# Two Swin blocks on one core: variances by one matmul, ln and exp on ScalarE in PSUM, and a new order of the parts

## The chip, the cores and the metric

One core of a Trainium2 chip runs the whole kernel as one program. The metric is device time in microseconds (us) of that program, lower is better; a comparison takes the median of several executions. The profile tells, for one execution, what each engine did: PE (TensorE, matmuls), DVE (VectorE), ACT (ScalarE), POOL (GpSimd), and the queue of DMA issues on SP.

## The reference

The input is eight images of 64 channels and 64 x 64 pixels. Four layers follow each other: two attentions over all pixels, then two Swin blocks behind a first layer norm, then an adaptive blur with an instance norm. Only the Swin part is touched. Cut to its core:

```python
def layernorm(x, g, b, eps=1e-05):
    mu = x.mean(-1, keepdims=True)
    var = ((x - mu) ** 2).mean(-1, keepdims=True)
    return (x - mu) * jax.lax.rsqrt(var + eps) * g + b

t = layernorm(t, pe_g, pe_b)
for i, shift in enumerate((0, SHIFT)):
    h = layernorm(x, n1g, n1b)                      # then rolled by shift, cut into 8x8 windows
    q, k, v = split(xw @ qw + qb)                   # 8 heads of 8
    attn = softmax(q * SCALE @ k.T + bias + mask)
    x = shortcut + unwindow(attn @ v @ pw + pb)
    h2 = layernorm(x, n2g, n2b)
    x = x + gelu(h2 @ f1w + f1b) @ f2w + f2b
```

All in fp32; each norm runs over the 64 channels of a pixel.

## The kernel before

The program is `_attention0`, `_attention1`, `_swins`, `_adaptive_blur`, one behind the other. The change touches `_swins` alone, which runs from about 3720 to 5549 us of the profiled span.

**Tiling.** An image is held as 128 partitions (64 channels, for the upper and the lower half of the image) and is cut into four chunks of 512 pixels per partition. A chunk of the first block is of kind 0 here, a plain chunk: it has two norms ahead of its attention ("pe" and "norm1"). A chunk of the second, shifted block is of kind 1: it has norm1 only. There are 8 x 4 chunks of each kind, 64 in all, in runs of four that mostly alternate (`CHUNKS`). Each chunk has four quads of windows, so there are 256 quads.

**Order.** `steps()` yields, for every chunk `it`, four steps u = 0 to 3, and each engine walks the same list and picks its own parts. In a step the engines work on quad n (its transposes), n+1 (its scores and softmax) and n-1 (its products with v), and also on parts of whole chunks: a = it+1 (norms, q, k, v ahead of its attention), b = it+2 (first mean, if it is a plain chunk), c = it-1 (output projection, third norm, first layer of the MLP, gelu) and f = it-2 (second layer of the MLP, final sum). The engines' queues are strictly in order, so the text of the four `for it, u, ...` loops is the schedule, and semaphores make an instruction wait for its data. There is one loop for each of POOL, ACT, DVE and PE.

**A quad's way.** `scores` (PE, L1277) writes PSUM tile `sp`; `add_bias` (DVE, L1144) takes it to `p`; `maxima` (DVE, L1151); `subtract` (POOL, L1014); `exponentials` (ACT, L1058); `transposes` (PE, L1285) writes `sp` again, so it waits also for `add_bias` of the next quad; `transposed` (ACT, L1064) takes it to `pt`; `products` (PE, L1300); `outputs` (DVE, L1161 and L1163). The next `scores` but one waits for `transposed`, since `sp` is one buffer. `keys` (POOL, L1008) prepares the masked keys and waits for `key_query` (DVE, L1181 and L1184) once a chunk.

**A norm's way.** `mean` (PE, L1244, one matmul of 512 columns), `centre` (DVE, L1128), `squares` (ACT, L1038), `square_sums` (PE, L1250, four matmuls with 2 columns each, so variances come out turned, 128 x 8), `variance` (ACT, L1042, 8 elements), `power` (POOL, L997, to the -0.5), `spread` (PE, L1260, eight matmuls that turn the result back and spread it over the channels of the pixel), `normal` (DVE, L1132), `scaled` (ACT, L1053). The PSUM tile is `lin_a` for norms ahead of the attention and `lin_c` for the third.

**The MLP.** `hidden` (PE, L1358), `gelu` (ACT, L1075, two instructions), `second_layer` (PE, L1363), `finished` (DVE, L1171). Gelu and Exp lie in different activation tables, so a table load stands ahead of each change. `values` is on PE (L1328) and, as four instructions that add the bias, on DVE (L1191). `early(a, b)` says whether, in step u = 3, `values`, `hidden` and `gelu` go ahead of the transposes or behind them; it is true where `a` or `b` is a plain chunk.

Of the kernel before, what the change touches and what calls it, by code (L numbers as in the profile page):

```python
# [10 lines left out]
ALU = mybir.AluOpType  # L11
# [812 lines left out]
def _swins(nc, keep, x_in, w, x_mid, x_out):  # L824
# [30 lines left out]
    with ExitStack() as ctx:  # L855
# [14 lines left out]
        half_w = sb("half_w", [128, 2])  # L870
# [6 lines left out]
        minus_half = sb("minus_half", [128, 2])  # L877
        xc = sb("xc", [128, 2, CH])
        sq = sb("sq", [128, 2, CH])
        var = sb("var", [128, 2, 4, 2])  # L880
        rstd = sb("rstd", [128, 2, 4, 2])
# [36 lines left out]
        loads = [(mean_w, "mean_w"), (half_w, "half_w"), (ident, "ident"), (hmask, "hmask"), (mask, "mask")]  # L918
# [23 lines left out]
        def early(a, b):  # L942

            return a is None or kind(a) == 0 or b is not None and kind(b) == 0
# [45 lines left out]
        @block.gpsimd  # L990
        def _(e):
            e.wait_ge(w_loaded, NLOAD)
            e.wait_ge(const_done, CONSTS)

            def power(st, n):
                e.wait_ge(norms_done[st], n * 3 + 2)
                e.tensor_tensor(rstd[:, st], var[:, st], minus_half[:].unsqueeze(1).broadcast_to([128, 4, 2]), ALU.pow)\  # L997
                    .then_inc(rs_done[st], 1)

            def keys(n):  # L1000

                m = n // NQ
                if n % NQ == 0:
                    e.wait_ge(qk_done, m * 2 + 1)
                if n >= 2:
                    e.wait_ge(s_done, n - 1)
                w0 = n % NQ * 2
                e.tensor_tensor(kb[:, n % 2], k[:, m % 2, w0:w0 + 2].unsqueeze(2).broadcast_to([128, 2, 4, WT]),  # L1008
                                hmask4[:].unsqueeze(1).unsqueeze(3).broadcast_to([128, 2, 4, WT]), ALU.mult)\
                    .then_inc(kb_done, 1)  # L1010

            def subtract(n):
                e.wait_ge(soft_done, n * 2 + 2)
                e.tensor_tensor(p[:, n % 2].rearrange("p (h m) -> p h m", m=WT), p[:, n % 2].rearrange("p (h m) -> p h m", m=WT),  # L1014
                                nmx[:, n % 2].unsqueeze(2).broadcast_to([128, 16, WT]), ALU.add).then_inc(less_done, 1)

            for it, u, a, b, c, f in steps():
                n = it * NQ + u
                if u != 2 and quad(n + 2):
                    keys(n + 2)  # L1020
                if u == 0 and a is not None and kind(a) == 0:
                    power(0, NORM[a])
                if quad(n + 1):
                    subtract(n + 1)
                if u == 1 and a is not None:
                    power(0, last_norm(a))
                if u == 2 and c is not None:
                    power(1, c)
                if u == 2 and quad(n + 2):
                    keys(n + 2)  # L1030

        @block.scalar
        def _(e):
            e.wait_ge(w_loaded, NLOAD)
# [5 lines left out]
            def variance(st, n):  # L1040
                e.wait_ge(norm_ps[st], n * 3 + 2)
                e.activation(var[:, st].rearrange("p a h -> p (a h)"), (lin_c[:] if st else lin_a[:, 0])[:, 0:8],  # L1042
                             ACT.Copy, bias=EPS).then_inc(norms_done[st], 1)
# [33 lines left out]
            for it, u, a, b, c, f in steps():  # L1077
                n = it * NQ + u
                has_a, has_c = a is not None, c is not None
                if u == 0 and has_a and kind(a) == 0:  # L1080
                    variance(0, NORM[a])
                if u == 1 and has_a:
                    squares(0, last_norm(a))
                if u == 2 and has_a:
                    scaled(0, last_norm(a), "norm1", a)
                if u == 2 and has_c:
                    variance(1, c)
                if u == 3 and has_c and early(a, b):
                    gelu(c)
                if quad(n):  # L1090
                    transposed(n)
                if u == 3 and has_c and not early(a, b):
                    gelu(c)
                if u == 0 and has_c:
                    turned(c)
                if u == 0 and has_a and kind(a) == 0:
                    scaled(0, NORM[a], "pe", a)
                if u == 1 and has_c:
                    squares(1, c)
                if u == 1 and has_a:  # L1100
                    variance(0, last_norm(a))
                if u == 3 and b is not None and kind(b) == 0:
                    squares(0, NORM[b])
                if quad(n + 1):
                    exponentials(n + 1)
                if u == 2 and has_c:
                    scaled(1, c, "norm2", c)

        @block.vector
        def _(e):  # L1110
            e.memset(minus_half[:], -0.5).then_inc(const_done, 1)
# [14 lines left out]
            def centre(st, n, src):  # L1126
                e.wait_ge(norm_ps[st], n * 3 + 1)
                e.tensor_tensor(xc[:, st], src, lin_c[:] if st else lin_a[:, 0], ALU.subtract).then_inc(normv_done[st], 1)  # L1128

            def normal(st, n):  # L1130
                e.wait_ge(norm_ps[st], n * 3 + 3)
                e.tensor_tensor(xn[:, st], xc[:, st], lin_c[:] if st else lin_a[:, 0], ALU.mult).then_inc(normv_done[st], 1)  # L1132
# [64 lines left out]
            for it, u, a, b, c, f in steps():  # L1197
                n = it * NQ + u
                has_a, has_c = a is not None, c is not None
                if quad(n + 1):  # L1200
                    add_bias(n + 1)
                if quad(n + 1) and (u or early(a, b)):
                    maxima(n + 1)
                if u == 0 and f is not None:
                    finished(f)
                if u == 0 and quad(n - 1):
                    outputs(n - 1)
                if u == 0 and not early(a, b) and quad(n + 1):
                    maxima(n + 1)
                if u == 0 and has_a and kind(a) == 0:  # L1210
                    normal(0, NORM[a])
                if u == 1 and has_c:
                    residual(c)
                if u == 1 and has_a:
                    if kind(a) == 1:
                        e.wait_ge(x_loaded[a % NC], LOADED[a])
                    centre(0, last_norm(a), kept(a)[:, a % NC])
                if u == 2 and has_a:
                    normal(0, last_norm(a))
# [3 lines left out]
                if u and quad(n - 1):  # L1223
                    outputs(n - 1)
# [5 lines left out]
                if u == 2 and has_a:  # L1230
                    key_query(a)
# [7 lines left out]
        def _(e):  # L1239
# [6 lines left out]
            def square_sums(st, n):  # L1246
                e.wait_ge(norms_done[st], n * 3 + 1)
                bank = lin_c[:] if st else lin_a[:, 0]
                for a in range(4):
                    ins = e.matmul(bank[:, 2 * a:2 * a + 2], sq[:, st, a * 128:a * 128 + 128], half_w[:],  # L1250
                                   start=True, stop=True)
                ins.then_inc(norm_ps[st], 1)

            def spread(st, n):
                e.wait_ge(rs_done[st], n + 1)
                for a in range(4):
                    for h in range(2):
                        r = slice(64 * h, 64 * h + 64)
                        bank = lin_c[r] if st else lin_a[r, 0]
                        ins = e.matmul(bank[:, a * 128:a * 128 + 128], rstd[:, st, a, h:h + 1].broadcast_to([128, 64]),  # L1260
                                       ident[:], start=True, stop=True)
                ins.then_inc(norm_ps[st], 1)
# [103 lines left out]
            for it, u, a, b, c, f in steps():  # L1366
# [4 lines left out]
                if u == 0 and f is not None:  # L1371
                    second_layer(f)
                if u == 0 and has_a and kind(a) == 0:
                    square_sums(0, NORM[a])
                if u == 3 and has_a and early(a, b):
                    values(a)
                if u == 3 and has_c and early(a, b):
                    hidden(c)
                if quad(n - 1):
                    products(n - 1)  # L1380
# [7 lines left out]
                if u == 2 and has_a:  # L1388
                    spread(0, last_norm(a))
                if u == 2 and has_c:  # L1390
                    square_sums(1, c)
                if quad(n):
                    transposes(n)
                if u == 0 and has_c:
                    turn_o(c)
                if u == 0 and has_a and kind(a) == 0:
                    spread(0, NORM[a])
                if u == 1 and has_c:
                    third_mean(c)
                if u == 1 and has_a:  # L1400
                    square_sums(0, last_norm(a))
                if u == 2 and has_a:
                    query_key(a)
                if u == 2 and has_c:
                    spread(1, c)
# [577 lines left out]
```

## Time and profile before

| what | value |
|---|---|
| median of 3 executions | 5971.25 us (5968.38 to 5976.4) |
| the profiled execution's own time | 5969.57 us |
| its span in the profile | 5967.8 us |
| PE busy over the span | 5511.5 us (92%) |
| DVE busy | 4281.7 us (72%) |
| ACT busy | 3926.9 us (66%) |
| POOL busy | 2600.0 us (44%) |
| mean granted TensorE clock | 0.966 of full speed |

The profile page gives per engine the time that it was busy, then slices of the span, the chain that ended last and groups of instructions by line. A timeline lists instructions in order of time, merged where they follow each other on the same line, with the idle time ahead of each group in brackets and the name of what ended it. PE's durations overlap a little at their ends, so the distance of two starts says what a part costs on PE.

### The profile page before, as it was taken

How to read it: one execution, taken by the hardware profiler on the slowest of the kernel's cores; microseconds unless marked ns; L12 is line 12 of the kernel's file. 1: busy time of each engine (PE TensorE's matmuls, PEld its weight loads, DVE VectorE, ACT ScalarE, POOL GpSimd, SP SyncE). 2: the span in 40 equal slices, each digit the busy share in tenths (PEclk: the TensorE clock that was granted, in tenths of full speed). 3: DMA queues.
4: the chain of work that ended last, by engine and by line, in shares of the span. 5: the costliest groups of instructions: out<-in, count | busy, mean ns of one | idle time of the engine just before them, and what ended most of it. 6: DMA issues, size and time to landing. Idle time of an engine off the chain costs nothing. (4 is left out here: it accounts for less than half of the span.)

```text
span 5967.8 us, 106225 instructions
## 1 busy us (share of the span) xinstructions
PE 5511.5 (92%) x42656; PEld 2385.4 (40%) x42656; DVE 4281.7 (72%) x6776; ACT 3926.9 (66%) x4351; POOL 2600.0 (44%) x2260
## 2 busy tenths in 40 slices
PE   6999999999999996999999997899999999998566
PEld 2222222222222222222222222666666666666355
DVE  6666666666666646999999996677777777666477
ACT  4777777777777773776777775456555555555465
POOL 2565666666665661211112211555555555555000
PEclk9999999999999997999999998999999999999688
DMA  1110101010110002011111101011111111111243
GB/s 33 26 26 15 27 17 33 8 33 10 34 26 8 17 10 64 22 33 28 40 39 40 33 15 26 13 21 22 21 20 24 20 22 22 20 22 15 80 125 89
DMA packets 213531, 178.29 MB, mean 30 GB/s; under 512 B 175728, under 2 KB 177648, under 8 KB 203824
## 3 DMA queue, kind: packets, MB, share of 16 engines
q1 hardware_dynamic: 213040, 171.50, 13.6%
q8 instruction: 338, 5.54, 0.4%
q14 instruction: 153, 1.25, 0.1%
HBM read 111.53 MB, written 47.19 MB: 27 GB/s over the span
## 5 line engine op out<-in xcount | busy, mean ns | idle before, releaser
L214 POOL TENSOR_TENSOR a_sum_p<-a_sum_p,a_p 128x512 f32<-128x512 f32 x960 | 1233.1, 1285 | 733.2 <-ACT a_p L265 731.3
L265 ACT ACTIVATE a_p<-a_s_ps 128x1024 f32<-128x1024 f32 x1024 | 1044.2, 1020 | 436.2 <-PE a_s_ps L460 430.4
L714 DVE TENSOR_SCALAR_CACHE_REDUCE a_p<-a_s_ps 128x1024 f32<-128x1024 f32 x1024 | 1212.6, 1222 | 69.3 <-PE a_s_ps L778 39.7
L680 ACT ACTIVATE a_p<-a_p,a_nrow 128x4096 f32<-128x4096 f32 x256 | 949.7, 3710 | 413.2 <-DVE a_nrow L717 413.2
L473 PE MATMUL a_acc<-a_p,a_vt 128*64 128x512 f32 x4096 | 1105.1, 618 | 0.6 <-ACT a_accs L251 0.6
L790 PE MATMUL a_acc<-a_p,a_vs 128*64 128x512 f32 x4096 | 1001.5, 610 | 1.1 <-ACT a_res L687 0.3
L345 DVE TENSOR_SCALAR_CACHE_REDUCE a_srow<-a_s_ps 128x1024 f32<-128x1024 f32 x512 | 626.4, 1223 | 345.8 <-PE a_s_ps L448 345.8
L355 DVE TENSOR_REDUCE a_mparts<-a_s_ps 128x1 f32<-128x1024 f32 x512 | 626.1, 1223 | 240.6 <-PE a_s_ps L448 240.6
L1014 POOL TENSOR_TENSOR w_p<-w_p,w_nmx 128x1024 f32<-128x1024 f32 x256 | 487.2, 1903 | 533.6 <-DVE w_nmx L1151 527.1
L448 PE MATMUL a_s_ps<-a_ks,a_qs 96*128 96x512 f16 x2048 | 627.6, 389 | 17.6 <-DMA a_ks<-a_hb 12.9
L642 POOL TENSOR_TENSOR a_rz<-a_z,a_minus_one 128x1 f32<-128x1 f32 x256 | 141.0, 551 | 1125.6 <-ACT a_p L680 1125.6
L460 PE MATMUL a_s_ps<-a_qs,a_ks 97*128 97x512 f16 x2048 | 621.0, 385 | 2.6 <-DMA a_qs<-a_mrow 2.1
L273 ACT ACTIVATE a_srow<-a_srow,a_zb 128x1024 f32<-128x1024 f32 x512 | 583.2, 1139 | 13.8 <-DVE a_zb L353 13.8
L1144 DVE TENSOR_TENSOR w_p<-w_sp,w_bias 128x1024 f32<-128x1024 f32 x256 | 313.5, 1225 | 212.7 <-PE w_sp L1277 211.9
L460 PEld LDWEIGHTS a_s_ps<-a_qs,a_ks 97*128 97x128 f16 x2048 | 119.0, 98 | 792.7 <-issue 697.7
L790 PEld LDWEIGHTS a_acc<-a_p,a_vs 128*64 128x64 f32 x4096 | 251.5, 137 | 417.6 <-issue 415.4
L778 PE MATMUL a_s_ps<-a_qs,a_ks 32*128 32x512 f16 x2048 | 371.6, 389 | 42.6 <-DMA a_ks<-a_packed 19.9
L1064 ACT ACTIVATE w_pt<-w_sp 128x1024 f32<-128x1024 f32 x256 | 261.0, 1020 | 209.3 <-PE w_sp L1285 208.9
L997 POOL TENSOR_TENSOR w_rstd<-w_var,w_minus_half 128x8 f32<-128x8 f32 x160 | 263.4, 1646 | 283.8 <-ACT w_var L1042 278.4
L473 PEld LDWEIGHTS a_acc<-a_p,a_vt 128*64 128x64 f32 x4096 | 202.7, 134 | 436.2 <-issue 423.4
L778 PEld LDWEIGHTS a_s_ps<-a_qs,a_ks 32*128 32x128 f16 x2048 | 95.3, 91 | 578.0 <-DVE a_p L714 502.5
L1277 PE MATMUL w_sp<-w_kb,w_q 32*64 32x256 f32 x4096 | 280.5, 387 | 41.2 <-ACT w_pt L1064 38.4
(167 smaller groups left out, 7312.0 us busy)
## 6 DMA issues: line engine op xcount, KB each, us to landing
bl_s<-bl_drow SPq DMA_DIRECT2D x8, 2048.0 KB, 7.2
a_xa<-x SPq DMA_DIRECT2D x8, 1024.0 KB, 7.5
a_xr<-x SPq DMA_DIRECT2D x16, 512.0 KB
a_rden<-a_rrow SPq DMA_DIRECT2D x64, 128.0 KB, 2.9
after_attention<-a_res SPq DMA_DIRECT2D x64, 128.0 KB, 2.4
a_xa<-after_attention SPq DMA_DIRECT2D x8, 1024.0 KB, 7.6
a_xr<-after_attention SPq DMA_DIRECT2D x16, 512.0 KB
a_qs<-a_packed SPq DMA_DIRECT2D x32, 256.0 KB, 4.6
```

The lines of the kernel that those rows point to most:

```text
L214: e.tensor_tensor(sum_p[:, y], sum_p[:, y], p[:, kt % NP, CH:UQ], ALU.add).then_inc(addp_done, 1)
L265: e.activation(p[:, kt % NP], s_ps[:, slot_b(kt)].rearrange("p a n -> p (a n)"), ACT.Exp).then_inc(exp_done, 1)
L273: e.activation(row, row, ACT.Exp, bias=zb[:, g % 2, t:t + 1], accum_out=zp[:, g % 2, t, c:c + 1])\
L345: e.tensor_scalar(srow[:, (g * ZT + t) % 2, c], piece, 1.0, None, ALU.mult, ALU.max, accum_out=mparts[:, y, t, c:c + 1]).then_inc(max_done, 1)
L355: e.reduce_max(mparts[:, y, t, c:c + 1], piece, AXX).then_inc(max_done, 1)
L448: ins = e.matmul(s_ps[:, slot_a(a), j], qs[0:96, y, q:q + 128], ks[0:96, y, k:k + CH], start=True, stop=True)
L460: ins = e.matmul(s_ps[:, slot_b(kt), j], ks[:, y, kt * 128:kt * 128 + 128], qs[:, y, q + j * CH:q + j * CH + CH], start=True, stop=True)
L473: ins = e.matmul(acc[64 * j:64 * j + 64, :], vt[:, y, kt], p[:, kt % NP, j * CH:j * CH + CH], start=kt == 0, stop=kt == KT - 1)
L680: e.activation(p[:, s], p[:, s], ACT.Exp, bias=nrow[:, s:s + 1], accum_out=z[:, s:s + 1]).then_inc(exp_done, 1)
L714: e.tensor_scalar(p[:, s, c * PW:c * PW + PW], s_ps[:, c % 2].rearrange("p a n -> p (a n)"), 1.0, None, ALU.mult, ALU.max, accum_out=nm[:, ...
L790: ins = e.matmul(acc[64 * h:64 * h + 64, b], vs[:, s], p[:, s, n * CH:n * CH + CH], start=kt == 0, stop=kt == KT - 1)
L1014: e.tensor_tensor(p[:, n % 2].rearrange("p (h m) -> p h m", m=WT), p[:, n % 2].rearrange("p (h m) -> p h m", m=WT), nmx[:, n % 2].unsqueez ...
```

## The change

- A norm's variance is now one matmul of the squares with the same 128 x 128 matrix as the mean (`square_means`): it comes out 128 x 512 in PSUM, already spread over the channels. `square_sums`, `spread`, `power` and `variance`, with the tiles `half_w`, `var`, `rstd` and `minus_half`, go.
- ACT makes the deviation in place in PSUM: Ln of (variance + eps), then Exp of -0.5 times that, two activations of 128 x 512 (`deviation`). The eps is a 128 x 1 operand. `normal` on DVE waits for the Exp.
- A table set that holds both Ln and Exp is loaded at the start and in each step u = 0, behind `transposed`; ahead of gelu its own table is loaded as before.
- All four loops have a new order, and `early(a, b)` is true only where `b` is a plain chunk (or there is no `a`).

```diff
         def early(a, b):
-            return a is None or kind(a) == 0 or b is not None and kind(b) == 0
+            return a is None or b is not None and kind(b) == 0
 # POOL
-                if u != 2 and quad(n + 2):
+                if quad(n + 2):
                     keys(n + 2)
-                if u == 0 and a is not None and kind(a) == 0:
-                    power(0, NORM[a])
                 if quad(n + 1):
                     subtract(n + 1)
-                if u == 1 and a is not None:
-                    power(0, last_norm(a))
-                if u == 2 and c is not None:
-                    power(1, c)
-                if u == 2 and quad(n + 2):
-                    keys(n + 2)
 # ACT
+            def deviation(st, n):
+                bank = lin_c[:] if st else lin_a[:, 0]
+                e.wait_ge(norm_ps[st], n * 2 + 2)
+                e.activation(bank, bank, ACT.Ln, bias=eps[:]).then_inc(norms_done[st], 1)
+                e.wait_ge(norms_done[st], n * 3 + 2)
+                e.activation(bank, bank, ACT.Exp, scale=-0.5).then_inc(rs_done[st], 1)
...
                 if u == 1 and has_a:
                     squares(0, last_norm(a))
                 if u == 2 and has_a:
                     scaled(0, last_norm(a), "norm1", a)
-                if u == 2 and has_c:
-                    variance(1, c)
-                if u == 3 and has_c and early(a, b):
-                    gelu(c)
                 if quad(n):
                     transposed(n)
...
+                if u == 0:
+                    e.preload_act_table_set("natural_log_exp_and_others")
+                    if has_a and kind(a) == 0:
+                        deviation(0, NORM[a])
+                    if has_c:
+                        turned(c)
+                    if has_a and kind(a) == 0:
+                        scaled(0, NORM[a], "pe", a)
+                if u == 1 and has_a:
+                    deviation(0, last_norm(a))
+                if u == 2 and has_c:
                     squares(1, c)
+                    deviation(1, c)
+                    scaled(1, c, "norm2", c)
+                if quad(n + 1):
+                    exponentials(n + 1)
                 if u == 3 and b is not None and kind(b) == 0:
                     squares(0, NORM[b])
+                if u == 3 and has_c:
+                    gelu(c)
 # DVE
+                if u == 1 and f is not None:
+                    finished(f)
+                if u == 1 and has_a and kind(a) == 0:
+                    normal(0, NORM[a])
+                if u == 2 and has_a:
+                    normal(0, last_norm(a))
                 if quad(n + 1):
                     add_bias(n + 1)
...
                 if u == 1 and has_c:
                     residual(c)
                 if u == 1 and has_a:
...
                     centre(0, last_norm(a), kept(a)[:, a % NC])
+                if u in (0, 2) and quad(n - 1):
+                    outputs(n - 1)
                 if u == 2 and has_a:
+                    key_query(a)
+                if quad(n + 1):
+                    maxima(n + 1)
...
 # PE
+            def square_means(st, n):
                 e.wait_ge(norms_done[st], n * 3 + 1)
+                mean(st, sq[:, st])
...
                 if quad(n + 1):
                     scores(n + 1)
-                if u == 0 and f is not None:
-                    second_layer(f)
-                if u == 0 and has_a and kind(a) == 0:
-                    square_sums(0, NORM[a])
                 if u == 3 and has_a and early(a, b):
                     values(a)
+                if quad(n - 1):
+                    products(n - 1)
                 if u == 3 and has_c and early(a, b):
                     hidden(c)
-                if quad(n - 1):
-                    products(n - 1)
...
                 if quad(n):
                     transposes(n)
+                if u == 0 and has_a and kind(a) == 0:
+                    square_means(0, NORM[a])
                 if u == 0 and has_c:
                     turn_o(c)
+                if u == 0 and f is not None:
+                    second_layer(f)
                 if u == 1 and has_c:
                     third_mean(c)
                 if u == 1 and has_a:
+                    square_means(0, last_norm(a))
                 if u == 2 and has_a:
                     query_key(a)
                 if u == 2 and has_c:
+                    square_means(1, c)
```

## Rows read from the trace of the kernel before

**Rows 1.** Busy time by stretch, middle of Swin: busy us (count) PE, PEld, DVE, ACT, POOL; clock.

```profile
3762.00:5500.00 1738.00, 1630.91 (x23638) 1136.44 (x23637) 1216.47 (x1820) 1002.00 (x1281) 984.01 (x659) 0.99 0.14 21
```

**Rows 2.** Timeline of PE, shifted chunks: start us, duration us, engine, line [idle before <-releaser].

```profile
4440.36 1.06 PE L1285 MATMUL w_sp<-w_ident,w_p 128*128 128x128 f32 x8 [0.39 <-DVE w_p L1144]
...
4443.51 1.09 PE L1277 MATMUL w_sp<-w_kb,w_q 32*64 32x256 f32 x16
4445.12 1.08 PE L1363 MATMUL w_lin_f<-w_g,w_w 128*64 128x512 f32 x4 [0.52 <-ACT w_g L1075]
4446.03 1.06 PE L1300 MATMUL w_o_ps<-w_v,w_pt 128*64 128x18 f32 x32
4447.49 1.09 PE L1285 MATMUL w_sp<-w_ident,w_p 128*128 128x128 f32 x8 [0.40 <-ACT w_p L1058]
4448.42 0.60 PE L1335 MATMUL w_lin_c<-w_ident,w_o 128*128 128x128 f32 x4
4449.79 1.09 PE L1277 MATMUL w_sp<-w_kb,w_q 32*64 32x256 f32 x16 [0.77 <-ACT w_pt L1064]
...
4452.76 1.12 PE L1244 MATMUL w_lin_a<-w_x,w_mean_w 128*128 128x512 f32 x2
...
4455.45 0.99 PE L1250 MATMUL w_lin_a<-w_half_w,w_sq 128*128 128x2 f32 x8
...
4460.79 1.07 PE L1285 MATMUL w_sp<-w_ident,w_p 128*128 128x128 f32 x8
...
4463.67 1.09 PE L1260 MATMUL w_lin_c<-w_ident,w_rstd 128*64 128x128 f32 x16
...
4470.37 1.09 PE L1277 MATMUL w_sp<-w_kb,w_q 32*64 32x256 f32 x16
```

**Rows 3.** Timeline of DVE, the same chunks.

```profile
4438.99 1.22 DVE L1144 TENSOR_TENSOR w_p<-w_sp,w_bias 128x1024 f32<-128x1024 f32 x1 [0.36 <-PE w_sp L1277]
...
4445.46 1.23 DVE L1144 TENSOR_TENSOR w_p<-w_sp,w_bias 128x1024 f32<-128x1024 f32 x1
...
4447.75 1.21 DVE L1151 TENSOR_REDUCE w_nmx<-w_p 128x16 f32<-128x1024 f32 x1
...
4459.99 0.69 DVE L1132 TENSOR_TENSOR w_xn<-w_xc,w_lin_a 128x512 f32<-128x512 f32 x1
...
4463.62 0.75 DVE L1184 TENSOR_SCALAR w_q<-w_lin_a,w_cols 128x512 f32<-128x512 f32 x1
```

**Rows 4.** Timeline of ACT, the same chunks.

```profile
4445.09 1.28 ACT L1058 ACT_TABLE_LOAD   x1
4446.38 1.06 ACT L1058 ACTIVATE w_p<-w_p 128x1024 f32<-128x1024 f32 x1
4448.62 1.02 ACT L1064 ACTIVATE w_pt<-w_sp 128x1024 f32<-128x1024 f32 x1 [1.18 <-PE w_sp L1285]
...
4450.97 1.06 ACT L1058 ACTIVATE w_p<-w_p 128x1024 f32<-128x1024 f32 x1 [0.84 <-POOL w_p L1014]
```

**Rows 5.** Timeline of POOL, the same chunks.

```profile
4449.04 1.90 POOL L1014 TENSOR_TENSOR w_p<-w_p,w_nmx 128x1024 f32<-128x1024 f32 x1 [4.59 <-DVE w_nmx L1151]
```

**Rows 6.** Groups by line, ACT, 3760 to 5500 us: busy us, mean ns | idle before.

```profile
L1075 ACT ACTIVATE w_g<-w_lin_f,w_cols 128x512 f32<-128x512 f32 x124 | 78.6, 685 | 12.8 <-PE w_lin_f L1358 12.5
L1053 ACT ACTIVATE w_h<-w_xn,w_cols 128x512 f32<-128x512 f32 x62 | 50.5, 815 | 108.3 <-DVE w_xn L1132 108.3
L1069 ACT ACTIVATE w_ot<-w_lin_c 128x512 f32<-128x512 f32 x63 | 37.3, 592 | 1.3 <-PE w_lin_c L1335 1.3
```

**Rows 7.** Timeline of PE, first scores of two plain chunks.

```profile
4305.20 1.09 PE L1277 MATMUL w_sp<-w_kb,w_q 32*64 32x256 f32 x16 [0.34 <-ACT w_pt L1064]
...
4333.17 1.09 PE L1277 MATMUL w_sp<-w_kb,w_q 32*64 32x256 f32 x16 [0.34 <-ACT w_pt L1064]
```

**Rows 8.** Timeline of PE where it ran slow, in a shifted chunk.

```profile
5345.04 1.94 PE L1285 MATMUL w_sp<-w_ident,w_p 128*128 128x128 f32 x8
...
5349.44 1.09 PE L1260 MATMUL w_lin_c<-w_ident,w_rstd 128*64 128x128 f32 x16
```

More of the change, by code:

```diff
@@ L869, in _swins @@
         mean_w = sb("mean_w", [128, 128])
-        half_w = sb("half_w", [128, 2])
         ident = sb("ident", [128, 128])
@@ L876, in _swins @@
         bias = [sb(f"bias{i}", [128, NV[i], 2, NH, WT]) for i in range(2)]
-        minus_half = sb("minus_half", [128, 2])
+        eps = sb("eps", [128, 1])
         xc = sb("xc", [128, 2, CH])
         sq = sb("sq", [128, 2, CH])
-        var = sb("var", [128, 2, 4, 2])
-        rstd = sb("rstd", [128, 2, 4, 2])
         xn = sb("xn", [128, 2, CH])
@@ L917, in _swins @@
         kept = lambda m: x if kind(m) else t
-        loads = [(mean_w, "mean_w"), (half_w, "half_w"), (ident, "ident"), (hmask, "hmask"), (mask, "mask")]
+        loads = [(mean_w, "mean_w"), (ident, "ident"), (hmask, "hmask"), (mask, "mask")]
         for i in range(2):
@@ L993, in _ @@
             e.wait_ge(const_done, CONSTS)
[L995 to L998, printed above, removed]
             def keys(n):
@@ L1038, in squares @@
                 e.activation(sq[:, st], xc[:, st], ACT.Square).then_inc(norms_done[st], 1)
[L1040 to L1043, printed above, removed]
+            def deviation(st, n):
[4 more added lines that the diff above has]
+                e.activation(bank, bank, ACT.Exp, scale=-0.5).then_inc(rs_done[st], 1)
             def scaled(st, n, which, m):
@@ L1079, in _ @@
                 has_a, has_c = a is not None, c is not None
-                if u == 0 and has_a and kind(a) == 0:
-                    variance(0, NORM[a])
                 if u == 1 and has_a:
@@ L1085, in _ @@
                     scaled(0, last_norm(a), "norm1", a)
-                if u == 2 and has_c:
-                    variance(1, c)
-                if u == 3 and has_c and early(a, b):
-                    gelu(c)
                 if quad(n):
                     transposed(n)
[L1092 to L1098, printed above, removed]
+                if u == 0:
+                    e.preload_act_table_set("natural_log_exp_and_others")
+                    if has_a and kind(a) == 0:
[7 more added lines that the diff above has]
+                if u == 2 and has_c:
                     squares(1, c)
-                if u == 1 and has_a:
-                    variance(0, last_norm(a))
+                    deviation(1, c)
+                    scaled(1, c, "norm2", c)
+                if quad(n + 1):
+                    exponentials(n + 1)
                 if u == 3 and b is not None and kind(b) == 0:
                     squares(0, NORM[b])
[L1104 to L1107, printed above, removed]
+                if u == 3 and has_c:
+                    gelu(c)
         @block.vector
         def _(e):
-            e.memset(minus_half[:], -0.5).then_inc(const_done, 1)
+            e.memset(eps[:], EPS).then_inc(const_done, 1)
             e.memset(v[:], 0.0).then_inc(const_done, 1)
@@ L1126, in centre @@
             def centre(st, n, src):
-                e.wait_ge(norm_ps[st], n * 3 + 1)
+                e.wait_ge(norm_ps[st], n * 2 + 1)
                 e.tensor_tensor(xc[:, st], src, lin_c[:] if st else lin_a[:, 0], ALU.subtract).then_inc(normv_done[st], 1)
             def normal(st, n):
-                e.wait_ge(norm_ps[st], n * 3 + 3)
+                e.wait_ge(rs_done[st], n + 1)
                 e.tensor_tensor(xn[:, st], xc[:, st], lin_c[:] if st else lin_a[:, 0], ALU.mult).then_inc(normv_done[st], 1)
@@ L1199, in _ @@
                 has_a, has_c = a is not None, c is not None
+                if u == 1 and f is not None:
[4 more added lines that the diff above has]
+                    normal(0, last_norm(a))
                 if quad(n + 1):
                     add_bias(n + 1)
-                if quad(n + 1) and (u or early(a, b)):
-                    maxima(n + 1)
-                if u == 0 and f is not None:
[L1205 to L1211, printed above, removed]
                 if u == 1 and has_c:
@@ L1217, in _ @@
                     centre(0, last_norm(a), kept(a)[:, a % NC])
+                if u in (0, 2) and quad(n - 1):
+                    outputs(n - 1)
                 if u == 2 and has_a:
-                    normal(0, last_norm(a))
+                    key_query(a)
+                if quad(n + 1):
+                    maxima(n + 1)
                 if u == 3 and has_a and early(a, b):
@@ L1222, in _ @@
                     values(a, 0)
-                if u and quad(n - 1):
+                if u in (1, 3) and quad(n - 1):
                     outputs(n - 1)
@@ L1229, in _ @@
                     centre(1, c, x2[:])
-                if u == 2 and has_a:
-                    key_query(a)
                 if u == 2 and has_c:
@@ L1244, in mean @@
                 e.matmul(lin_c[:] if st else lin_a[:, 0], mean_w[:], src, start=True, stop=True).then_inc(norm_ps[st], 1)
-            def square_sums(st, n):
+            def square_means(st, n):
                 e.wait_ge(norms_done[st], n * 3 + 1)
[L1248 to L1262, printed above, removed]
+                mean(st, sq[:, st])
             def scores(n):
@@ L1370, in _ @@
                     scores(n + 1)
-                if u == 0 and f is not None:
-                    second_layer(f)
-                if u == 0 and has_a and kind(a) == 0:
-                    square_sums(0, NORM[a])
                 if u == 3 and has_a and early(a, b):
                     values(a)
+                if quad(n - 1):
+                    products(n - 1)
                 if u == 3 and has_c and early(a, b):
                     hidden(c)
-                if quad(n - 1):
-                    products(n - 1)
                 if u == 1 and has_c:
@@ L1387, in _ @@
                         first_mean(a)
[L1388 to L1391, printed above, removed]
                 if quad(n):
                     transposes(n)
+                if u == 0 and has_a and kind(a) == 0:
+                    square_means(0, NORM[a])
                 if u == 0 and has_c:
                     turn_o(c)
-                if u == 0 and has_a and kind(a) == 0:
-                    spread(0, NORM[a])
+                if u == 0 and f is not None:
+                    second_layer(f)
                 if u == 1 and has_c:
@@ L1400, in _ @@
                 if u == 1 and has_a:
-                    square_sums(0, last_norm(a))
+                    square_means(0, last_norm(a))
                 if u == 2 and has_a:
@@ L1404, in _ @@
                 if u == 2 and has_c:
-                    spread(1, c)
+                    square_means(1, c)
                 if u == 3 and has_c and not early(a, b):
```

## The prediction

> **What bounds the kernel now.** I read the busy times by stretch first. In the middle of the Swin part PE is busy 1630.9 of 1738 us, 94%; DVE has 70%, ACT 58%, POOL 57% [rows 1]. So PE is the bound there, nearly without gaps, and less work on PE can pay only until another queue takes over. Then PE's timeline, for the period: from the first scores of one chunk to those of the next a shifted chunk takes 4470.37 - 4443.51 = 26.86 us [rows 2], a plain one 27.97 us [rows 7]. The reader is to see the brackets: PE idles 0.3 to 0.8 us at a time, for transposed, exponentials, add_bias or gelu [rows 2]. Last the timelines of DVE, ACT and POOL [rows 3 to 5], for the distance from one instruction's start to the start of the one that waits for it. The rest of the program is unchanged and I leave it at nothing.
>
> **PE's work.** A norm loses its square sums (0.99) and its spread (1.09) and gains one matmul like the mean (1.12) [rows 2]: about 1.0 us less for each of 160 norms, three in a plain chunk and two in a shifted one. If PE stayed gapless, a plain chunk would fall by these 3.1 us and its two idle times of 0.34 [rows 7], a shifted one by 2.1 and its 2.4 us of idle (five brackets of 0.3 to 0.8 [rows 2]), 266 us in all. So the question is only whether the other queues follow. I walked the new order through the four queues and summed the longest loop of each kind of chunk, letter by letter below.
>
> **The new norm.** The matmul's result is with ACT after about 1.13 us (as transposes to transposed, 4447.49 to 4448.62) [rows 2, 4]. Ln has a pointer bias and reads PSUM, as gelu: 0.69; Exp reads PSUM with immediates, as the copy of L1069: 0.59 [rows 6]; with two handovers of 0.05 (ACT's end 4447.44 to PE's start 4447.49 [rows 2, 4]) **D = 1.38 us**. No row has ACT writing PSUM. Low end 1.16 (a tenth off each), high end 2.6, if reading and writing one bank halves the rate; I take the rows' value. The Trainium skill (ScalarE: Activation LUTs, "What happens when an exp ACTIVATE runs") says that PSUM is ScalarE's lower-latency destination, without a figure; no run here shows it yet, and it would point to the low end, some 25 us less in the sum.
>
> **Shifted chunk, the loop.** (a) Transposes of u=3, hidden, values, then scores of u=0: 3.15 [rows 2], as before. (b) add_bias of u=0 stands behind DVE's four values instructions and starts 1.95 behind the scores [rows 2, 3]; from its start to the transposes that wait for it 1.37 (4438.99 to 4440.36) [rows 2, 3]. (c) Then turn_o and, new here, second_layer: 0.93 + 0.60 + 0.91 = 2.44 [rows 2]; this hides transposed (2.30 to the next scores [rows 2]). (d) The steps of u=1 keep PE full, as before, up to the square means: 5.66 (4449.79 to 4455.45) [rows 2]. (e) 1.13 + D to normal. (f) normal now stands ahead of add_bias(n+1) in u=2, and transposes wait for that add_bias: 0.65 (0.69 less some overlap) + 1.37 [rows 3]. (g) Transposes to q on DVE 2.83 [rows 2, 3]. (h) maxima stand behind key_query now: 0.70, then maxima to subtract 1.29, subtract to exp 1.93, exp to the transposes of u=3 1.11 [rows 2 to 5]. Sum: 3.15 + 1.95 + 1.37 + 2.44 + 5.66 + 1.13 + 1.38 + 0.65 + 1.37 + 2.83 + 0.70 + 1.29 + 1.93 + 1.11 = **26.96**. Beside (g) and (h) runs a second way of the same length: Transposes to square means 2.88 [rows 2], 1.13 + D to normal(1), 0.7 + 0.8 through scaled, then exp 1.11: 8.0 against 7.86. So 27.0 to 27.1 against 26.86, **+0.15**: the 2.1 us off PE come back as stalls, 1.3 us in u=0 (b), 1.4 in u=2 (f), 1.9 in u=3 (h), each right behind the products.
>
> **Plain chunk, the loop.** It runs through ACT: from the transposes of u=2 2.88 + 1.13 + D to normal(1); 0.65; add_bias to maxima 1.25; 1.29; 1.93; exp and squares about 1.65; gelu's table 1.29; gelu 1.3; transposed 1.04; table 1.29; D (pe norm); normal 0.72; scaled 0.87; from the second mean to the square means 2.69; 1.13 + D; 0.65; 1.37 [rows 2 to 6]. Sum **27.2** against 27.97, **-0.75**. The table load behind transposed of u=0 is bare here: before, gelu and its table ran ahead of transposed in u=3, under values and products. As a row shows, exp starts 1.29 behind a load's start (4445.09 to 4446.38) [rows 4]; the Trainium skill (the same page, "What ACT_TABLE_LOAD costs") counts 2.66 us for a switch, drain included. By that each plain chunk would gain 2 x 1.37 us and the end would be near 6050; the row speaks against it.
>
> **What costs nothing.** POOL loses power and is free; keys in u=2 now stands ahead of subtract and waits for k, but is done (about 1.1 us behind k) when maxima are. finished moves one step back, so stores start some 6 us later; buffers are two chunks (54 us) deep and loads are issued four chunks ahead: no wait, and if so at most 1 us at an image's edge. turned waits for the table in u=0 and projection waits for turned: by the walk it is in time by 0.4 us in a shifted chunk and late by 0.4 in a plain one, where the way through the pe norm is late by more and hides it.
>
> **The clock.** Six times in the Swin part PE ran at the lower level, 1.2 GHz in place of 2.4, for 3 to 7 us. Each time the engine had just done products of 18 columns, an idle 0.3 us and square sums of 2 columns, with one other group between or ahead; rows 8 have one of the six. One such fall costs 5349.44 - 5345.04 = 4.40 for what else takes 2.88, so 1.5 us [rows 2, 8]; two of the six lasted twice as long: 12 us in all. These places go with the square sums. New ones come: products (1.04) and a bare stall behind, 3.0 us together in u=3 of a shifted chunk and 2.4 in u=2 of every chunk, and both lie in the loops, so a fall there is paid in full. Bounds: no fall, 0, and one at each of the 96 places, 144 us. I take 20 (of the 64 weaker places one in ten, the rate of before; of the 32 stronger ones two in five): **+30 us**.
>
> **The sum**, against the profiled 5969.6 (1.7 below the median): 32 x -0.75 = -24; 32 x 0.15 = +5; fill and drain of the pipeline, three norms each some 2.6 us shorter, -8; old falls -12; new falls +30. 5969.6 - 9 = **5961**.
>
> **Rivals.**
> - *The clock holds.* Same loops, no new falls: 5931. For it: idle times of 0.8 us in rows 2 led to no fall. Against: 3.0 us with nothing but 18-column products has no like in the trace.
> - *PE stays the bound.* The change does all that it saves: 5969.6 - 266 = about 5700. It needs DVE's add_bias not to wait behind normal; the code says it does.
> - *The clock falls at most stalls* (slower). Place: transposes and query_key of u=2, hidden and values of u=3. From 35 falls on (+52 us) it passes the loops' gain; at 60 of 96 it gives 6021.
> - *ACT is slow in place in PSUM* (slower): D = 2.6. The plain loop has three D, the shifted one or two: +1.2 x (3 + 1.3) x 32 = +165, near 6125. Exp in place in SBUF runs at full rate [rows 4], which speaks against it.
> - *The switch costs 2.66 us*: 6050, no chance of its own, since the row has 1.29.
>
> **How the numbers follow.** Forecast, loops as summed and 10 to 30 falls: 0.50, its own range 5935 to 5990. Clock holds 0.20; PE-bound 0.06; many falls 0.17; slow in PSUM 0.07. About 0.2% (12 us) is what a measurement of this kernel can tell from no change. The forecast case splits 0.22 faster, 0.22 within, 0.06 slower, since it lies 10 us below the median. Faster 0.22 + 0.20 + 0.06 = 0.48; within 0.22; slower 0.06 + 0.17 + 0.07 = 0.30. Range 5905 to 6030: below, the held clock with the low D (5931 - 25); above, 65 falls.
>
> **What would show it.** In the profile after: a shifted chunk's period near 27.0 and a plain one's near 27.2 where the clock is full; PE idle 1.2 to 1.5 us ahead of the transposes of u=2, ended by DVE add_bias, and 1.8 to 2.0 us ahead of those of u=3 in shifted chunks, ended by ACT exp; PE's busy share down from 94% to about 85%; Ln near 0.69 and Exp near 0.59; granted clock below 0.99 in that stretch. A shifted period of 25 us, or idle times under 1 us, would show the walk wrong; Ln or Exp over 1 us the PSUM guess.

## The result, and the profile after

The changed kernel is slower: 5989.15 us against 5969.03 us of the kernel before (medians of 9 runs each), ratio 1.0038, 95% interval 1.0028 to 1.0048. The forecast was 5961 us, so a gain. The profiled execution took 5990.11 us, 20.5 more than that of before.

The page of the kernel after, engines and granted clock:

```profile
span 5988.3 us, 99190 instructions
PE 5434.9 (91%) x39136; PEld 2177.5 (36%) x39136; DVE 4258.3 (71%) x6776; ACT 4112.6 (69%) x4518; POOL 2337.7 (39%) x2100
PEclk9999999999999997999999998999999999999678
```

Busy time by stretch, the same stretch as [rows 1]: us (count) of PE, PEld, DVE, ACT, POOL, then the granted clock.

```profile
3762.00:5500.00 1738.00, 1536.44 (x19934) 926.18 (x19934) 1174.70 (x1791) 1157.57 (x1414) 721.33 (x496) 0.95 0.16 20
```

PE's share fell from 94% to 88% and the granted clock from 0.99 to 0.95. PE had less to do, yet no less time passed: it idles, and it is slow for part of the time. Who it waited for in that stretch (total us, times, longest):

```profile
PE w_sp L1255 <- DVE w_p L1130: 125.6, 124, 1.2
PE w_sp L1255 <- ACT w_p L1046: 60.8, 33, 2.0
```

L1255 are the transposes, L1130 is add_bias (the stalls of u=0 and u=2), L1046 exponentials (that of u=3): the stalls that the walk of the prediction had put there. The timeline of PE through a shifted chunk of after, which answers to [rows 2]:

```profile
4443.94 1.11 PE L1270 MATMUL w_o_ps<-w_v,w_pt 128*64 128x18 f32 x32
4446.85 1.31 PE L1255 MATMUL w_sp<-w_ident,w_p 128*128 128x128 f32 x8 [1.80 <-ACT w_p L1046]
4448.09 2.08 PE L1328 MATMUL w_lin_f<-w_h,w_w 64*128 64x512 f32 x4
4450.10 1.54 PE L1298 MATMUL w_lin_a<-w_wv,w_hw 64*64 64x64 f32 x64
4451.58 1.09 PE L1247 MATMUL w_sp<-w_kb,w_q 32*64 32x256 f32 x16
4452.60 1.11 PE L1270 MATMUL w_o_ps<-w_v,w_pt 128*64 128x18 f32 x32
4454.91 1.06 PE L1255 MATMUL w_sp<-w_ident,w_p 128*128 128x128 f32 x8 [1.19 <-DVE w_p L1130]
...
4464.01 1.09 PE L1247 MATMUL w_sp<-w_kb,w_q 32*64 32x256 f32 x16
4465.03 1.11 PE L1270 MATMUL w_o_ps<-w_v,w_pt 128*64 128x18 f32 x32
4467.39 1.31 PE L1255 MATMUL w_sp<-w_ident,w_p 128*128 128x128 f32 x8 [1.25 <-DVE w_p L1130]
4468.50 3.36 PE L1289 MATMUL w_lin_a<-w_hw,w_wqk 128*128 128x512 f32 x4
```

The reader is to see two things. First, the idle times are 1.80 (u=3), 1.19 (u=0) and 1.25 us (u=2); the walk had 1.9, 1.3 and 1.4. Second, behind the stalls of u=3 and u=2 PE ran at the lower level: hidden took 2.08 in place of 1.13, values 1.54 in place of 1.16, query_key 3.36 in place of 1.88. I call such a place a fall. I counted them on PE's timeline, by groups that took over 0.2 us more than that group usually does: 6 between 3765 and 5505 us in the kernel before, with 12.8 us of excess, and **55 in the kernel after, with 88.6 us** (1.61 each). Of these, 32 lie at the transposes and query_key of u=2, 22 behind the stall of u=3, one in u=0. The granted clock in the two traces gives the same count: 6 stretches at half of full speed before, 27 us in all, and 55 after, 188 us.

Not every stall ends in a fall, and not every place is alike. At u=2 the idle time is 1.25 us, and 32 of 63 such places fell. At u=0 it is 1.19 us ahead of a shifted chunk, behind the same products, and only one of 33 fell. What makes the difference these runs do not show.

The period of a chunk, from the scores of u=0 to those of the next chunk, without falls and with them. Periods at a change of kind are left out:

| us | before, no fall in it | after, no fall in it | after, mean |
|---|---|---|---|
| plain chunk (22 periods) | 27.96 | 26.61 | 27.23 |
| shifted chunk (25 periods) | 26.86, the first of a run 25.80 (7 of 25) | 26.81 | 29.07 |

So the new order gains where the clock is full, 1.35 us in a plain chunk and nothing in a shifted one. The clock takes more than that back, above all in shifted chunks, where two stalls can end in a fall.

ACT's part, groups by line, 3760 to 5500 us (answers to [rows 6]; L1029 is Ln, L1031 Exp, L1063 gelu, L1057 turned):

```profile
L1063 ACT ACTIVATE w_g<-w_lin_f,w_cols 128x512 f32<-128x512 f32 x122 | 77.1, 683 | 0.7
L1029 ACT ACTIVATE w_lin_a<-w_lin_a,w_eps 128x512 f32<-128x512 f32 x92 | 60.9, 662 | 21.0 <-PE w_lin_a L1228 20.6
L1031 ACT ACTIVATE w_lin_a<-w_lin_a 128x512 f32<-128x512 f32 x92 | 53.5, 582 | 2.9
L1057 ACT ACTIVATE w_ot<-w_lin_c 128x512 f32<-128x512 f32 x62 | 36.9, 595 | 0.4
```

### The profile page after: what moved, and what is told of

Its sections match the earlier page's. It is cut to its first block and busy times, and to the rows that moved or that the text cites. A ratio compares the mean times of both kernels' runs of the same rounds, so it can differ in the third digit from the quotient of the medians.

```text
span 5988.3 us, 99190 instructions
## 1 busy us (share of the span) xinstructions
PE 5434.9 (91%) x39136; PEld 2177.5 (36%) x39136; DVE 4258.3 (71%) x6776; ACT 4112.6 (69%) x4518; POOL 2337.7 (39%) x2100
## 3 DMA queue, kind: packets, MB, share of 16 engines
q14 instruction: 153, 1.25, 0.1%
## 5 line engine op out<-in xcount | busy, mean ns | idle before, releaser
L1255 PE MATMUL w_sp<-w_ident,w_p 128*128 128x128 f32 x2048 | 294.4, 290 | 192.8 <-DVE w_p L1130 129.5
L1000 POOL TENSOR_TENSOR w_kb<-w_k,w_hmask 128x512 f32<-128x512 f32 x256 | 266.0, 1039 | 394.4 <-DVE w_k L1167 394.4
L1255 PEld LDWEIGHTS w_sp<-w_ident,w_p 128*128 128x128 f32 x2048 | 236.0, 147 | 267.3 <-ACT w_p L1046 190.6
L1130 DVE TENSOR_TENSOR w_p<-w_sp,w_bias 128x1024 f32<-128x1024 f32 x256 | 312.2, 1220 | 27.0 <-PE w_sp L1247 25.9
```

Source lines behind the costliest of these rows:

```text
L1255: ins = e.transpose(sp[:, a // 4, a % 4 * 128:a % 4 * 128 + 128], p[:, n % 2, a * 128:a * 128 + 128], ident[:])
```

## The experiments

The clock theory: the order by itself gains, and the falls behind the stalls take more than that. Its rival: the norm's longer way through ACT and the table loads in the open are the loss, and the clock only follows. All ratios are to the kernel before, on the same chip in the same session. Its median lay between 5962 and 5978 us in these sessions, so differences of times between sessions are good to some 10 us only; the ratios and the periods are the safer measure.

### e1, e2, e3: wide matmuls in the stalls

The changed kernel and one helper on PE, called between products and transposes; its PSUM bank is free there, so nothing is added but work for PE. e1 has both calls, e2 that of u=2, e3 that of u=3.

```diff
+            def filler(k, bank):
+                for _ in range(k):
+                    e.matmul(bank, mean_w[:], bias[1][:, 0, 0].rearrange("p h m -> p (h m)"), start=True, stop=True)
...
+                if u == 2 and quad(n):
+                    filler(1, lin_f[:, 1])
+                if u == 3 and not early(a, b) and quad(n):
+                    filler(2, lin_f[:, 1])
                 if quad(n):
                     transposes(n)
```

> The changed kernel with filler matmuls on PE (mean_w by 512 columns of the bias tile into the free second half of lin_f, its result is never read): one in u=2 and two in u=3 where early is false, each between products and transposes, so inside the stalls of 1.25 and 1.95 us. The computation is unchanged. Clock theory: the order costs little by itself, 55 stretches at the lower clock cost it about 1.6 us each; with the stalls filled by 512-column matmuls the falls go (under 10 left) and the time is 5989 - 50 x 1.6 = about 5908. Rival (ACT's longer path and bare table loads are the loss, the clock only follows): filling brings nothing, 5980 to 5995.

Measured: 5907.18 us, ratio 0.9882 (0.9869 to 0.9894). Six falls are left in the whole part: three in u=0, which has no filler, three behind the last scores, where the pipeline drains, and none behind the filled stalls. The timeline of PE in e1 (L1253 is the filler):

```profile
4428.18 1.11 PE L1274 MATMUL w_o_ps<-w_v,w_pt 128*64 128x18 f32 x32
4429.23 1.13 PE L1253 MATMUL w_lin_f<-w_bias,w_mean_w 128*128 128x512 f32 x2
4430.54 1.06 PE L1259 MATMUL w_sp<-w_ident,w_p 128*128 128x128 f32 x8 [0.19 <-DVE w_p L1130]
4431.44 1.88 PE L1293 MATMUL w_lin_a<-w_hw,w_wqk 128*128 128x512 f32 x4
...
4435.45 1.11 PE L1274 MATMUL w_o_ps<-w_v,w_pt 128*64 128x18 f32 x32
4436.50 1.98 PE L1253 MATMUL w_lin_f<-w_bias,w_mean_w 128*128 128x512 f32 x4
4438.37 1.09 PE L1259 MATMUL w_sp<-w_ident,w_p 128*128 128x128 f32 x8
4439.39 1.13 PE L1332 MATMUL w_lin_f<-w_h,w_w 64*128 64x512 f32 x4
```

The transposes start as far behind the scores as in after, and query_key and hidden have their short times. The periods are 26.61 and 26.80 us, those of after without falls. So the filler changed the clock and not the loops.

> Only the filler of u=2 (one 512-column matmul). Clock theory: the 32 falls of u=2 go, those 22 of u=3 stay: 5989 - 51 = about 5938. Rival: 5980 to 5995.

Measured: 5944.88 us, ratio 0.9944 (0.9931 to 0.9957); 18 falls, 16 of them at u=3 and none at u=2.

> Only the fillers of u=3 (two 512-column matmuls where early is false). Clock theory: the 22 falls of u=3 go, those 32 of u=2 stay: 5989 - 35 = about 5954. Rival: 5980 to 5995.

Measured: 5937.69 us, ratio 0.9932 (0.9920 to 0.9944); 26 falls, 24 of them at u=2, none behind the stall of u=3. It came out 16 us better than expected; u=2 had 24 falls in place of the 32 of after. Each fill removes the falls of its own place. Their gains over after, 44 and 51 us, add up to more than the 82 us of both together, since each also left fewer falls in the other place. The rival's 5980 to 5995 is out.

### e4: the same stalls, narrow matmuls

```diff
+            def filler(k, bank):
+                for i in range(4 * k):
+                    e.matmul(bank[:, 0:2], bias[1][:, 0, 0].rearrange("p h m -> p (h m)")[:, i % 4 * 128:i % 4 * 128 + 128],
+                             mean_w[:, 0:2], start=True, stop=True)
```

> As e1, the changed kernel with the same stalls filled, but by narrow matmuls: 128 x 128 weights and 2 columns each, 4 in u=2 and 8 in u=3, in the manner of the old square sums (about 1.0 and 2.0 us of PE). Theory that the clock goes by the columns that PE streams: falls stay near 55 and the time is 5980 to 6010. Rival, that it goes by PE being occupied at all: falls go as in e1, about 5907 to 5920.

Measured: 5990.65 us, ratio 1.0030 (1.0019 to 1.0042), and 54 falls with 89.7 us of excess. The busy time by stretch, then a stall of u=3 on PE's timeline that ended in a fall:

```profile
3762.00:5500.00 1738.00, 1655.74 (x20897) 1046.50 (x20900) 1172.92 (x1787) 1154.82 (x1411) 719.34 (x495) 0.94 0.16 20
```

```profile
4383.44 1.11 PE L1275 MATMUL w_o_ps<-w_v,w_pt 128*64 128x18 f32 x32
4384.49 1.95 PE L1253 MATMUL w_lin_f<-w_mean_w,w_bias 128*128 128x2 f32 x16
4386.47 1.14 PE L1260 MATMUL w_sp<-w_ident,w_p 128*128 128x128 f32 x8
4387.53 2.08 PE L1333 MATMUL w_lin_f<-w_h,w_w 64*128 64x512 f32 x4
```

PE is busy 95% of the stretch, more than in the kernel before, and its clock is 0.94, as low as after's 0.95. The stall here is filled to within 0.1 us and hidden still takes 2.08 us. So what helped in e1 is not that the engine was busy: in these places matmuls of 2 columns did no more for the clock than idle time.

### e10: one wide matmul in u=3 in place of two

```diff
-                    filler(2, lin_f[:, 1])
+                    filler(1, lin_f[:, 1])
```

> e1 with one wide filler in place of two in u=3: of the 1.95 us stall about 1.0 stays idle, behind products and one matmul of 512 columns. If what matters is that PE does some wide work in that stretch, the falls stay away as in e1: about 5907. If the stretch must be filled in full, some of the 22 falls of u=3 come back, up to 5940.

Measured: 5903.34 us, ratio 0.9898 (0.9880 to 0.9915), 3 falls, none of them behind the stall of u=3. One wide matmul in the stall is enough; the other 0.74 us of it stay idle.

### e5: the new norm in the old order

The kernel before, with the norm's edits of the change at the old places (the diff is cut to ACT and PE; power goes too):

```diff
-            def variance(st, n):
+            def deviation(st, n):                      # as in the change
...
-                    variance(0, last_norm(a))
+                    deviation(0, last_norm(a))
...
-                if u == 2 and has_a:
-                    spread(0, last_norm(a))
                 if u == 2 and has_c:
-                    square_sums(1, c)
+                    square_means(1, c)
```

> The kernel before with the new norm alone (variance by one matmul, Ln and Exp in place in PSUM at the places where variance stood, no power, no spread, the Ln and Exp table loaded behind gelu) in the old order of all parts. Theory that the new order puts DVE's normal and maxima where PE must wait for them: without it PE stays nearly gapless, 160 norms x 1.0 us less, 5820 to 5880, with few falls of the clock. Rival (the norm on ACT is itself the loss, whatever the order): 5960 to 6000.

Measured: 5970.57 us, ratio 0.9988 (0.9980 to 0.9997). My expectation missed by 90 us, and the time lies in the rival's span. The timeline of PE says why, in u=2 of a shifted chunk:

```profile
4422.50 1.11 PE L1277 MATMUL w_o_ps<-w_v,w_pt 128*64 128x18 f32 x32
4423.55 1.13 PE L1235 MATMUL w_lin_c<-w_sq,w_mean_w 128*128 128x512 f32 x2
4424.51 1.04 PE L1262 MATMUL w_sp<-w_ident,w_p 128*128 128x128 f32 x8
4426.61 1.98 PE L1296 MATMUL w_lin_a<-w_hw,w_wqk 128*128 128x512 f32 x4 [1.07 <-ACT w_hw L1043]
4429.70 1.09 PE L1254 MATMUL w_sp<-w_kb,w_q 32*64 32x256 f32 x16 [1.10 <-POOL w_kb L1000]
4430.72 1.11 PE L1277 MATMUL w_o_ps<-w_v,w_pt 128*64 128x18 f32 x32
4432.23 1.94 PE L1262 MATMUL w_sp<-w_ident,w_p 128*128 128x128 f32 x8 [0.39 <-DVE w_p L1135]
```

query_key waits 1.07 us for the norm and the next scores 1.10 us for keys, which in the old order stand behind subtract. Over the middle of Swin these two waits come to 65 and 68 us, and the wait of scores for transposed grows from 38 to 78. So the time off PE is lost to waits, and plain chunks even grow to 28.32 us. In this order the new norm gains next to nothing, as the rival said; that this holds whatever the order is refuted by e1 and e7. Only 8 falls come, 12.8 us as before. Neither of the two waits stands right behind products, and none of the falls begins there: all eight lie at the transposes of u=3 in shifted chunks, behind products and 0.4 us of idle time, as the last row shows. The new norm needs a new order; the one it got gains 1.7 us a plain chunk over this one and has 47 more falls.

### e6: add_bias ahead of normal in u=2

```diff
-                if u == 2 and has_a:
-                    normal(0, last_norm(a))
                 if quad(n + 1):
                     add_bias(n + 1)
+                if u == 2 and has_a:
+                    normal(0, last_norm(a))
```

> The changed kernel with one swap on DVE: in u=2 add_bias stands ahead of normal(0, last). No fillers. By the walk the transposes of u=2 come 0.8 us earlier (stall 1.25 to 0.4), then query_key waits 0.4 us for hw, so a chunk gains 0.4 to 0.5 us (64 x 0.45 = 29) and the 32 falls of u=2 go (51 us), the 22 of u=3 stay: about 5910. Rival (the stall only moves to query_key in full, and with it the falls): 5975 to 5995.

Measured: 5933.66 us, ratio 0.9943 (0.9929 to 0.9957). The stall of u=2 is 0.40 us and query_key waits 0.28; the periods without falls are 26.20 and 26.51, 0.3 to 0.4 us less than after's. None of the 31 falls lies at u=2. But 29 lie at u=3, against 22 in after, and they cost more each (56.9 us for all 31). The 22 us over what 22 falls at 1.6 would cost are most of the 24 by which the time lies above its expectation. The stall of u=3 is 1.80 us as in after, and it ended in a fall more often. How often a stall ends in one depends on more than that stall; on what, no run shows.

### e7: e6 with wide fillers in u=0 and u=3

```diff
+                if u == 3 and not early(a, b) and quad(n):
+                    filler(2, lin_f[:, 1])
+                if u == 0 and quad(n) and 0 <= it < NCHUNK and kind(min(it + 1, NCHUNK - 1)) == 1:
+                    filler(1, lin_c[:])
```

> e6 with wide fillers in the stalls that it leaves: two 512-column matmuls in u=3 where early is false, and one in u=0 of chunks ahead of a shifted one. Clock theory: no falls in the loops are left; e1's 5907 less the 29 us of the swap and a few us for u=0: about 5875. Rival (the fillers delay what stands behind them once the stalls are shorter): 5900 to 5920.

Measured: **5877.12 us, ratio 0.9848 (0.9834 to 0.9861)**, and it leaves nothing of the reference out. The periods are 26.20 and 26.50 us in nearly every chunk, and no fall lies ahead of the drain. This version beats both kernels.

### e8, e9: the norm's way through ACT made longer

One more copy in each deviation, its result not read. In e8 it is put into e7, in e9 into e1.

```diff
+                e.activation(sq[:, st], bank, ACT.Copy)
                 e.activation(bank, bank, ACT.Ln, bias=eps[:]).then_inc(norms_done[st], 1)
```

> The version with add_bias first and wide fillers (e7), and in each deviation one more ACT instruction ahead of Ln: a copy of the PSUM bank into the sq tile, whose result is not read (about 0.5 us of ACT more from the square means to normal). The walk of the prediction has this way three times in the plain chunk's loop and once or twice in the shifted one's: periods 26.20 + 1.5 = 27.7 and 26.50 + 0.5 to 1.0 = 27.0 to 27.5, the whole 64 to 80 us over e7, about 5950. Rival (PE with its fillers, or DVE, sets the period and ACT has slack): under 10 us over e7, under 5890.

Measured: 5915.28 us, ratio 0.9922 (0.9905 to 0.9938), 38 over e7, with periods 27.12 and 26.71. That is between the expectation (64 to 80 over) and its rival (under 10). The copy delays Ln by 0.49 us (ACT's timeline, 4415.11 to 4415.60), and a plain chunk pays 0.92, a shifted one 0.21: fewer times than I wrote. With add_bias ahead of normal the transposes of u=2 no longer hang on the norm, and I had carried the loop of after over to an order in which it is cut.

> The same extra copy in each deviation (0.49 us, as measured in e8), now in e1: the changed kernel's own order with wide fillers in u=2 and u=3. Here add_bias of u=2 does wait behind normal, so the prediction's loops hold as written: the norm's way three times in the plain chunk (26.61 + 1.47 = 28.1) and twice in the shifted one (26.80 + 0.98 = 27.8). The whole 32 x 2.45 = 78 us over e1, about 5985. Rival (the loops are not what sets the period, and e8's small rise was their true share): as in e8, plain +0.9 and shifted +0.2, about 5945.

Measured: 5977.37 us, ratio 1.0020 (1.0010 to 1.0029), 70 over e1, no falls; periods 28.08 and 27.67, that is +1.47 and +0.87 us against 1.47 and 0.98 expected. So in the order of the change the norm's way lies three times in a plain chunk's loop, as the walk had it, and nearly twice in a shifted one's, where the walk had once or twice.

## Why the prediction was wrong

**The step that failed** is the term for the clock, "I take 20 ... +30 us". It should have been +89. Where falls can come, and what one costs, were right; the count was not: 55 falls, 88.6 us. I had taken one in ten of the 64 places of u=2, after the rate of the kernel before, and 32 of them fell, half; of the 32 stronger ones I took two in five and 22 fell. The nearest rows were the wrong ones to scale by: before, the products of u=2 were followed by 0.3 us of idle time and then by spread, a full group; after, 1.25 us of nothing follow. The prediction also treated the stall of u=0 as harmless without a reason; it was, with one fall, and that was luck. The price of one, 1.5 us from [rows 2, 8], measured 1.61. With 55 falls at 1.61 my own sum gives 5961 - 30 + 89 = 6020. That is 31 us too high, for the loops and some of the rest were mis-sized the other way: two errors that partly cancel. The rival "the clock falls at most stalls", with 0.17 and a turning point of 35 falls, is what happened in kind, though its 6021 for 60 falls is as much too high. Its turning point was misread as well: at 1.5 us each the forecast gain of the rest, 39 us, is used up at 26 falls; at 35 the loss is as large as the 12 us of noise.

**The loops** were right in place and a little long (the terms of the plain one add up to 27.27, not 27.2). Shifted: 26.96 to 27.1 forecast, 26.81 measured. Plain: 27.2 forecast, 26.61 measured, so -1.35 in place of -0.75. On the timelines of after, D is 1.31 in place of 1.38 (Ln 0.66, Exp 0.58), three times; query_key with a mean behind it takes 1.79 in place of 1.98; gelu to transposed 1.15 in place of 1.3; the rest are some steps of 0.05. The guess that ACT in PSUM is near its usual speed held.

**The stalls** are where they were put and end on whom they should: 1.25 and 1.19 us on add_bias, 1.80 to 1.97 on exponentials. e9 shows the loops behind them, e6 that the stall of u=2 is the order of two DVE instructions.

**Fill and drain** were taken at -8 and gave -9.5 in after, -12.4 in e1. e1 has after's order almost without falls, and its profiled execution took 5904.05 us, 65.5 less than before's. The two traces, cut at the first and the last scores, divide this. From the first instruction of Swin to the first scores it is 5.6 us less (40.1 for 45.7), from there to the last scores 47.4 (1709.5 for 1756.8), from there to Swin's end 6.8 (34.4 for 41.2). The last 5.8 lie ahead of and behind Swin, where the two kernels have the same code, so they are no gain of the change. In the 47.4 the loops give 32 x -1.35 + 32 x 0.2 = -37 (0.2, since before's shifted chunks mean 26.65) and the falls 8.7 - 12.8 = -4; the other 6 lie in the chunks at a change of kind. The same cut of after shows -5.6, +32.3 and -3.9: all of its loss is between the first and the last scores. In the fill and in the drain the granted clock is at half of full speed for some 60 us each, before and after alike; the falls counted for these two leave that out.

**The sum as measured.** From e1 to after the profiled executions differ by 86.1 us, the excess in falls by 88.6 - 8.7 = 79.9. So without most of the falls the change gains some 60 us in Swin, and with them the kernel loses 20. "PE stays the bound" (5700) and "slow in place in PSUM" (6125) are out; "a switch costs 2.66 us" too: in after gelu starts 1.30 behind its table load and Ln 1.30 behind its own.

## What to carry to other kernels

Before taking work off the bound engine, walk the in-order queues once around the loop with the distances of the trace; here that placed each new stall of a shifted chunk within 0.15 us. Then price the stalls twice: as time, and by what they do to the clock of TensorE, where a stall of 1.2 to 2 us right behind narrow matmuls can cost more than the work that was saved. How often one ends in a fall could not be told from the rows of the kernel before; it took a run. If such a stall can't be removed, a wide matmul into a free bank is a cheap patch, worth some 80 to 90 us here (e1 against after).

## What the runs showed of the hardware

- TensorE fell from 2.4 to 1.2 GHz for some 3 us at a time around stalls of only 1.25 to 1.97 us, when 1.1 us of 18-column products came right before them: 54 of the 55 falls of after, at 96 such stalls. Behind the 1.19 us stalls of u=0, with the same products before them, it fell once in 33. In e5, with 1.1 us waits elsewhere, it fell 8 times. No run changed what stands ahead of one and the same stall, so the part of the products is argued and not shown.
- Filling the stalls with 2-column matmuls did not help: 54 falls at 95% busy (e4). One 512-column matmul in each did (e10: 3 falls, two of them in the drain).
- ACT reads and writes one PSUM bank in place as fast as it reads PSUM and writes SBUF: Ln of 512 elements 0.662 us with a pointer bias (gelu into SBUF 0.683), Exp 0.582 (copy into SBUF 0.595). This agrees in sign with what the Trainium skill (ScalarE: Activation LUTs, "What happens when an exp ACTIVATE runs") says of PSUM as the lower-latency destination, though the functions differ; the difference is 0.01 to 0.02 us.
